# TensorE's order where attention ends: one value product a step later, one q product and one k product on other sides of a transpose

## The diff under test

The value product of the FFN for block 2 (`("v", 2)`) moves from behind the scores of step 14 to behind those of step 15. The q product of linear attention for block 0 (`q3`) moves ahead of the last turn of sums, and the k product (`k3`) ahead of the turn of the last attention output, behind the turn of sums.

```diff
-           13: [("ht3", 0), ("rk", 2)], 14: [("v", 2)]}
+           13: [("ht3", 0), ("rk", 2)], 15: [("v", 2)]}
...
+            late_job("q3", 0)
             pe.wait_ge(ot_s, UNITS // QUADS)
             for t in range(TPC):
                 last = pe.transpose(ps[:, B_OUT, t * P:(t + 1) * P], ot[:, (UNITS // QUADS - 1) % 2, t * P:(t + 1) * P], ident)
             last.then_inc(last_s, 1)
-            late_job("q3", 0)
+            late_job("k3", 0)
             do_beside(LAST_ITEM)
-            late_job("k3", 0)
             pe.wait_ge(ring_used, ring(LAST_ITEM))
```

## What the kernel has to compute

```python
x = x + attn_a(_layernorm(x), qkv_w, qkv_b, proj_w, proj_b)   # 16 heads of 8, rotary, softmax over 2048 keys
x = x + ffn(_layernorm(x), W_r, W_k, W_v, mu_r, mu_k)         # x_prev: the row before
x = x + attn_b(_layernorm(x), w_qkv, w_proj, b_proj)          # linear attention, relu(q), relu(k)
x = x + ffn(_layernorm(x), W_r, W_k, W_v, mu_r, mu_k)

def ffn(x):
    r = sigmoid(xr @ W_r.T); k = relu(xk @ W_k.T) ** 2
    return r * (k @ W_v.T)
def attn_b(x):
    q, k, v = split(x @ w_qkv.T); z = 1 / (q . sum(k) + eps)
    return (q @ (k.T v)) * z @ w_proj.T + b_proj
```

## The kernel as it stood

| | |
|---|---|
| median of 3 runs | 719.33 us (718.98 to 719.39) |
| the profiled execution's own time | 718.19 us |
| span of its profile | 716.2 us |
| PE busy | 676.9 us, 95% |
| DVE busy | 666.4 us, 93% |
| ACT busy | 626.0 us, 87% |
| granted TensorE clock, mean | 0.998 |

### Profiler output for the unedited kernel

How to read it: one execution, slowest core, us unless ns; L and a number is a source line. 1 busy time by engine, 2 the same in 40 slices (tenths; PEclk the granted TensorE clock), 3 DMA queues, 4 the chain that set the end, 5 groups by cost and what they waited for, 6 DMA issues and landing times. The chain is left out here.

```text
span 716.2 us, 19094 instructions
## 1 busy us (share of the span) xinstructions
PE 676.9 (95%) x7859; PEld 267.6 (37%) x7862; DVE 666.4 (93%) x776; ACT 626.0 (87%) x1160; POOL 255.3 (36%) x630
## 2 busy tenths in 40 slices
PE   8679899999999999999999999999999999998876
PEld 4443233333333333333333333333333333355655
DVE  7799799999999999999999999999999999895487
ACT  5649799999999999999999999999999999975345
POOL 7858747677114211411142114111421141212331
PEclk9999999999999999999999999999999999999999
DMA  4001222000000000000000000000000000000002
GB/s 128 9 16 31 42 43 52 17 17 17 16 17 17 16 16 16 17 16 16 17 17 16 17 16 17 16 16 16 17 16 16 17 16 9 9 2 1 1 1 59
DMA packets 50246, 14.93 MB, mean 21 GB/s; under 512 B 45680, under 2 KB 49904, under 8 KB 50160
## 3 DMA queue, kind: packets, MB, share of 16 engines
q1 hardware_dynamic: 50160, 13.72, 8.7%
HBM read 2.29 MB, written 1.05 MB: 5 GB/s over the span
## 5 line engine op out<-in xcount | busy, mean ns | idle before, releaser
L1357 DVE TENSOR_REDUCE mpart<-ps 128x2 f32<-128x1024 f32 x512 | 581.5, 1217 | 15.3 <-PE ps L927 15.3
L718 ACT ACTIVATE probs<-ps 128x512 f32<-128x512 f32 x1024 | 554.1, 596 | 28.6 <-PE ps L992 12.0
L942 PE MATMUL ps<-probs,vt 128*32 128x256 f32 x4096 | 325.0, 391 | 3.0 <-ACT kn_raw L707 2.1
L992 PE MATMUL ps<-qb,kb 64*128 64x256 bf16 x2048 | 200.8, 275 | 6.7 <-DMA qb<-qn_raw 4.0
L927 PE MATMUL ps<-kb,qa 64*128 64x512 bf16 x1024 | 195.7, 380 | 5.9 <-ACT kb L634 3.3
L992 PEld LDWEIGHTS ps<-qb,kb 64*128 64x128 bf16 x2048 | 59.5, 94 | 214.9 <-ACT probs L718 192.8
L942 PEld LDWEIGHTS ps<-probs,vt 128*32 128x32 f32 x4096 | 81.9, 108 | 144.0 <-issue 71.2
L508 POOL TENSOR_SCALAR negm<-mpart 128x8 f32<-128x8 f32 x32 | 7.8, 245 | 264.4 <-DVE mpart L1357 264.4
L927 PEld LDWEIGHTS ps<-kb,qa 64*128 64x128 bf16 x1024 | 50.1, 93 | 35.9 <-ACT kb L634 3.9
L501 POOL TENSOR_TENSOR excess<-mpart,negm 128x8 f32<-128x8 f32 x96 | 19.4, 202 | 90.2 <-DVE mpart L1357 84.9
L551 POOL TENSOR_TENSOR rsum<-first_raw,negone 128x32 f32<-128x32 f32 x7 | 38.2, 5459 | 0.0
(11 more groups left out here) (126 smaller groups left out, 388.6 us busy)
## 6 DMA issues: line engine op xcount, KB each, us to landing
x<-x_dram SPq DMA_DIRECT2D x4, 256.0 KB, 6.5
qb<-qn_raw SPq DMA_TRANSPOSE x64, 2.4
out_dram<-x SPq DMA_DIRECT2D x4, 256.0 KB, 2.3
qa<-qn_raw SPq DMA_TRANSPOSE x62, 2.4
w<-w_dram SPq DMA_DIRECT2D x1, 641.0 KB, 7.9
kb<-kn_raw SPq DMA_TRANSPOSE x32, 2.4
w<-w_dram SPq DMA_DIRECT2D x1, 384.0 KB, 5.8
kc<-k_dram SPq DMA_DIRECT2D x1, 192.0 KB, 2.9
```

The source lines that it names most:

```text
L718: act.activation(probs[:, j % PROBS, :], ps[:, bank(key), :], ACT.Exp, scale=SCALE).then_inc(ring_used, 1)
L942: last = pe.matmul(ps[32 * h:32 * h + 32, B_OUT, cols], vt[:, 2 * s + half, HQ * quad_of(n) + h, :], probs[:, j % PROBS, half * QW:(half + ...
L992: last = pe.matmul(ps[:, bank(key), half * QW:(half + 1) * QW], kb[rows, 2 * quad_of(n) + h // 2, tile * P:(tile + 1) * P], qb[rows, n % 2 ...
L1357: dve.tensor_reduce(mpart[:, n % 2, t, 2 * pr:2 * pr + 2, j], ps[:, B_PAIR + 2 * pr:B_PAIR + 2 * pr + 2, :], AX.X, ALU.max).then_inc(pair_ ...
```

## On the chip

The kernel needs nearly the same time, 0.28% more.

The changed kernel takes 721.12 us (median of 18 runs, 719.84 to 723.35) against 719.20 us before (18 runs, 717.64 to 720.61). The ratio is 1.0028, with a 95% interval of 1.0021 to 1.0036: slower, by 1.5 to 2.6 us.

The account below looks back on a forecast made before the run. Block 3's chain from division through projection, norm and FFN was taken to set the end. The division 1.7 us later, less 0.05 us for the k product, gave +1.65 us on 719.20: forecast 721.0 us, range 720.2 to 721.8.

Parts of the forecast that it names:

- nothing behind the division hides a delay: Behind block 3's division, VectorE waits 2.59 us and TensorE 1.19 us, with no other work to hide a delay.
- the value product would wait for the last exp of the step before: Block 2's product, behind step 15's scores that need step 14's last exp, starts near 649.1 us, 2.2 us later.
- all of the slack was the division's wait: At block 3's division, the 0.53 us wait for turned sums is all the slack; it starts 1.7 us later.
- the turned sums would come 0.5 us earlier: At attention's end, the last exp and turned sums come about 0.5 us earlier, but VectorE isn't there to take them.
- the k product moved from before the projection gives back 0.05 us: Behind the last turn, the k product no longer stands before the projection: an estimated 0.05 us back.
- The sum of the forecast: Over attention's end, the later division less the k product's gain: +1.65 us, all of it on the chain.
- The other side named in the forecast: Step 15's scores don't wait for the last exp; with VectorE free, earlier turned sums save 0.5 us: 718.8 us.

## Afterwards

### Why the prediction was right

The main cause: the value product of the FFN for block 2 starts 2.3 us later than before, and the division of block 3's sums stands behind it on VectorE, through that block's add, statistics and norm. 0.5 to 0.6 us of this is slack, and the rest, 1.7 us, is on the chain that sets the end. With the value product moved alone the kernel took 721.48 us against 719.20 before (ratio 1.0030, 1.0015 to 1.0044); with the two other moves alone 718.96 (0.9997); and with the whole change, but VectorE's division ahead of that norm, 719.18 (1.0000).

Point by point (an "offset" is the time from the start of the exps of attention's step 14, the last but one, in the same trace; up to there all kernels do the same work):

- That nothing behind the division hides a delay. Right: VectorE's wait for the projection (2.59 us) and TensorE's for the norm behind it (1.19 us) are unchanged, and the 1.7 us arrive at VectorE's last instruction as 1.74.
- That the value product would wait for the last exp of the step before. Right in its mechanism: ahead of the last three score matmuls of step 15 TensorE stood idle for 0.21 us until ScalarE's exp released it, and in a kernel that has the product between the scores of the first and of the second pair of heads, where it needn't wait for the last exp, it starts 0.98 us sooner (some 0.3 us of that, an estimate from four score matmuls that take 0.35 us without a wait, is the four that no longer stand ahead of it, and the rest is waiting). It was forecast 2.2 us late and is 2.32 us late; the matmul that takes the freed bank starts 0.06 us behind the exp's end (offset 2.12 against 2.06), and the last three take 0.32 us, not 0.23.
- That all of the slack was the division's wait, 0.53 us before. Nearly: in the kernel with the product between the pairs of heads, a product 1.34 us later moved the division by 0.73, a slack of 0.61. The norm ended at 653.43 and the division's wait is counted from there, but back to back the reciprocal starts before the norm's printed end (the starts of both are 1.03 us apart, the norm lasts 1.11), so the room was 0.08 us larger. The forecast was 0.1 us short in the lateness of the product and 0.08 us short in the slack. That the two cancel is luck: division forecast 1.7 us late, measured 1.72.
- That the turned sums would come 0.5 us earlier. This was mis-sized. With the value product moved alone they come 0.36 us earlier, and in the changed kernel 0.18 us (turn at offset 6.36 against 6.54). The last exps do end 0.66 us sooner (offset 4.03 against 4.69), but TensorE then has the value product ahead of the trailing sums and, in the changed kernel, the q product ahead of the turn. It had no price, as VectorE wasn't free; it would have had one if the division had stood ahead of the norm, where by the trace 0.24 us were gained.
- That the k product moved from before the projection gives back 0.05 us. No gain can be read: from division to add it is 3.46 us in the changed kernel, 3.47 with the value product moved alone, 3.48 before, and 0.01 to 0.02 us is the scatter of these positions. The moved q product has a small price of its own, not forecast: with the two products moved and the value product where it was, the division is 0.13 us later. In the changed kernel this hides behind VectorE's delay.
- The sum of the forecast, +1.65 us, is 1.74 by the traces and 1.9 by the medians (1.5 to 2.6 by the ratio's interval). The other side named in the forecast, 718.8 us with scores that don't wait for the exp, did not come about, since the scores do wait, and VectorE wasn't free when the sums were turned.

The Trainium skill, "PSUM — Partial Sum Buffer", section "Engine vs sequencer instructions", says that the queues of ScalarE, VectorE and GpSimdE are strictly first in, first out. The traces agree: in the changed kernel the turned sums lay ready from 655.86 us, and the division waited for the norm ahead of it in the program until 657.85, though VectorE stood idle for 0.96 of these 1.99 us, waiting for GpSimd's root.

### What to carry to other kernels

When a job moves on one engine, look at who takes its result, and at what stands behind that taker in its own program: here a product that was urgent for nobody delayed, through an in-order VectorE, a division that was urgent. The slack is close to the wait in brackets before that urgent instruction (0.53 us read, 0.61 measured), and it is worth reading before moving anything by 2.3 us. If the job has to be late, reorder its consumer as well; putting the division ahead of the norm took back the whole loss.

### What the runs showed of the hardware

Profiles of kernels with the same first 640 us differ by up to 4 us before they come to the changed code. The exps of step 14 start at 646.74 (before), 648.90 (changed), 648.13 (q and k products moved alone), 645.77 (value product moved alone), 648.45 (changed, division ahead of the norm) and 649.78 us (changed, value product between the head pairs). Between the first two, 1.70 of the 2.16 us arise from 75 to 83 us: the first units of attention wait for queries that a DMA transposes, and behind that wait TensorE runs at a lower clock. TensorE's timelines there, before and then changed, with its wait for that DMA:

```profile
75.05 0.61 PE L992 MATMUL ps<-qb,kb 64*128 64x256 bf16 x4 [3.33 <-DMA qb<-qn_raw]
```

```profile
75.50 0.61 PE L992 MATMUL ps<-qb,kb 64*128 64x256 bf16 x4 [3.79 <-DMA qb<-qn_raw]
```

and ScalarE's timelines of the stretch behind it, in the same order:

```profile
77.67 1.09 ACT L718 ACTIVATE probs<-ps 128x512 f32<-128x512 f32 x2 [0.90 <-PE ps L992]
79.09 33.40 ACT L718 ACTIVATE probs<-ps 128x512 f32<-128x512 f32 x60 [0.33 <-PE ps L992]
```

```profile
78.11 1.09 ACT L718 ACTIVATE probs<-ps 128x512 f32<-128x512 f32 x2 [0.89 <-PE ps L992]
80.09 1.09 ACT L718 ACTIVATE probs<-ps 128x512 f32<-128x512 f32 x2 [0.89 <-PE ps L992]
81.91 32.26 ACT L718 ACTIVATE probs<-ps 128x512 f32<-128x512 f32 x58 [0.73 <-PE ps L992]
```

The transposed queries come 0.45 us later in the changed kernel. While TensorE waits for them (3.33 and 3.79 us in the brackets), its granted clock falls in both traces to 0.50, the 1.2 GHz level. It is back at 1.00, the 2.4 GHz level, from 78.5 us before, but only from 82.0 us in the changed kernel, so the low stretch lasts some 3.4 us in one and 6.8 us in the other (estimates from the clock in windows of half a microsecond). A step of attention takes 1.98 us at 0.50 (scores at 75.05 and 77.03 us) and 1.11 us at 1.00 (79.78 and 80.89 us). The same step's scores then start at 83.11 us before and at 84.81 us after, 1.70 us apart; at the next wait of ScalarE the two kernels are 2.03 us apart (113.12 and 115.15 us).

The other traces fit. With the value product alone TensorE waited only 2.31 us for the queries, its clock stayed at 1.00 from 71 to 84 us (it had been lower before, 0.72 on average from 54.4 to 60.5 us), and its step 14 starts earliest. In the three others the clock was at 0.50 until 81.0 us (q and k alone), 81.5 (division first) and 82.0 (between head pairs), and their step 14 starts in that order; the last of them was already 1.4 us late at 55.90 us, where the others' exps start at 54.5. No run here set out to move this wait, and why the low stretch is twice as long in one trace as in the other stays open.

Against this scatter, positions counted from the start of step 14's exps repeat to a few hundredths of a microsecond between kernels of the same order (value product at 0.12 us in the two kernels that have it behind the scores of step 14, and at 2.44 us in the three that have it behind those of step 15), which is what made differences of 0.1 us readable here and not in the times.
